# Two layers of cross-attention, experts and a ternary FFN: the order of the first group's row, statistics, magnitude and small-load pieces

### What is the reference?

```python
# x, ctx: (16, 128, 256)
x = x + _L0_xattn_ref(_layernorm(x), mask, ctx, ctx, wq, wk, wv, wo)   # keys: ctx and the projected rows
x = x + _L0_ffn_ref(_layernorm(x), ...)      # 16 routed experts, 2 of them a row, and 2 shared ones
x = x + _L1_xattn_ref(_layernorm(x), ctx, ...)   # 16 heads, 4 key/value heads, rotary positions
x = x + _L1_ffn_ref(_layernorm(x), W_up, W_gate, W_down)   # ternary weights

def _L0_xattn_ref(x, mask, k_cache, v_cache, wq, wk, wv, wo):
    q, k_new, v_new = (einsum('bsd,ed->bse', x, w) for w in (wq, wk, wv))
    k, v = concatenate([k_cache, k_new], 1), concatenate([v_cache, v_new], 1)
    attn = softmax(einsum('bqd,bkd->bqk', q, k) / sqrt(256))
    return einsum('bqd,ed->bqe', einsum('bqk,bkd->bqd', attn, v), wo)
```

### Which lines change?

The statistics of a group become a piece of their own (stat), apart from its normalisation (rows0). In the first group, the rows of group 0 are normalised ahead of the statistics of group 1, and the key copies (k) and the row maxima of the scores (s) of group 0 come ahead of the statistics of group 2, which now stand behind group 0's output projection (o). The magnitudes stand at other places of the list, and scales stands behind the scores of group 1. The loads of chunk 7, of ctx of group 1 and of x of group 2 are issued ahead of a set of small loads for the second layer, and x of group 3 behind three small ones; the two bias loads get a semaphore of their own.

```diff
--- before.py
+++ after.py
@@ -115,8 +115,8 @@
 
 def front():
 
-    p = [("rows0", 0), ("xt", 0), ("q", 0), ("rows0", 1), ("mags", 0), ("k", 0), ("mags", 1), ("mags", 2), ("s", 0), ("mags", 3)]
-    mags = {(0, "v"): (4,), (0, "pt"): (5, 6), (0, "q"): (7, 8)}
+    p = [("stat", 0), ("rows0", 0), ("xt", 0), ("q", 0), ("stat", 1), ("rows0", 1), ("k", 0), ("mags", 0), ("s", 0), ("mags", 1)]
+    mags = {(0, "xt"): (2,), (0, "v"): (3,), (0, "pt"): (4,), (0, "at"): (5,), (0, "k"): (6, 7), (0, "o"): (8,)}
     high = {(0, "kv1"): (0,), (1, "pt"): (1,), (1, "k"): (2,), (1, "kv1"): (3,), (2, "pt"): (4,), (2, "k"): (5,), (3, "pt"): (6,),
             (3, "route"): (7,)}
     sent = {(2, "pt"): (0,), (2, "k"): (1, 2), (2, "kv1"): (3,), (3, "pt"): (4,), (3, "at"): (5,), (3, "gates"): (6,),
@@ -128,11 +128,11 @@
         later += [("xt2", g - 1)] if g else []
         later += [("at", g)]
         later += [("k", g + 1)] if g + 1 < NG else []
-        later += [("scales",)] if g == 0 else []
         later += [("route", g - 1), ("gates", g - 1)] if g else []
         later += [("o", g)]
-        later += [("rows0", g + 2)] if g + 2 < NG else []
+        later += [("stat", g + 2), ("rows0", g + 2)] if g + 2 < NG else []
         later += [("s", g + 1)] if g + 1 < NG else []
+        later += [("scales",)] if g == 0 else []
         ranked = [("rank", g - 1)] if g else []
         if g + 1 < NG:
             later += [("rows1", g), ("kv1", g), ("split_keys", g)] + ranked
@@ -516,7 +516,7 @@
         filled = {name: sem(f"filled_{name}") for name in sorted(set(RING.counter.values()))}
         emptied = {st: sem(f"emptied_{st}") for st in RING.stages}
         x_in, ctx_in, ctxT_in = sems("x_in", NG), sems("ctx_in", 2), sems("ctxT_in", 2)
-        w_attn0, w_attn0v, w_small = sem("w_attn0"), sem("w_attn0v"), sem("w_small")
+        w_attn0, w_attn0v, w_small, w_biases = sem("w_attn0"), sem("w_attn0v"), sem("w_small"), sem("w_biases")
         w_queries = sem("w_queries")
         w_chunk = sems("w_chunk", CHUNKS)
         consts, zeroed, pads = sem("consts"), sem("zeroed"), sem("pads")
@@ -625,21 +625,21 @@
             for dst, src in ((wv0, "wv0"), (wo0, "wo0")):
                 sp.dma_start(dst, a[src].rearrange("(b p) e -> p b e", p=P)).then_inc(w_attn0v, 16)
             load_ctx(0)
-            sp.dma_start(gb[:], a["gb"]).then_inc(w_small, 16)
-            sp.dma_start(ub[:], a["ub"]).then_inc(w_small, 16)
+            sp.dma_start(gb[:], a["gb"]).then_inc(w_biases, 16)
+            sp.dma_start(ub[:], a["ub"]).then_inc(w_biases, 16)
             load_chunk(6)
             load_ctxT(1)
+            load_chunk(7)
+            load_ctx(1)
+            load_x(2)
             for dst, src in ((wk1, "wk1"), (wk1r, "wk1r"), (wv1, "wv1"), (bk1, "bk1"), (rope, "rope")):
                 sp.dma_start(dst[:], a[src]).then_inc(w_small, 16)
             sp.dma_start(bv1[:], a["bv1"].broadcast_to([P, KV * HD])).then_inc(w_small, 16)
-            load_chunk(7)
-            load_ctx(1)
-            load_x(2)
             load_chunk(8)
-            load_x(3)
             sp.dma_start(wa[:], a["wa"].rearrange("(b p) e -> p b e", p=P)).then_inc(w_small, 16)
             sp.dma_start(b2[:], a["b2"]).then_inc(w_small, 16)
             sp.dma_start(iota_e[:], a["iota"].broadcast_to([P, E])).then_inc(w_small, 16)
+            load_x(3)
             for c in range(3):
                 load_chunk(c)
 
@@ -1232,7 +1232,7 @@
 
             def kv1(g):
                 if g == 0:
-                    pe.wait_ge(w_small, 16 * 11)
+                    pe.wait_ge(w_small, 16 * 9)
                 room("k1", g)
                 for r, w in enumerate((wk1, wk1r)):
                     for j in range(GB):
@@ -1505,10 +1505,6 @@
                 mean_and_variance(0, g)
 
             def rows0(g):
-                if g == 0:
-                    statistics0(0)
-                if g + 1 < NG:
-                    statistics0(g + 1)
                 normalise(0, g, xn0[g % 2])
 
             def k(g):
@@ -1563,7 +1559,7 @@
                 third, m = divmod(c, 3)
                 if first:
                     dve.wait_ge(zeroed, 2)
-                    dve.wait_ge(w_small, 16 * 11)
+                    dve.wait_ge(w_biases, 16 * 2)
                     for n, bias in enumerate((gb, ub)):
                         dve.tensor_reduce(mags6[:, 4 + n:5 + n], bias[:], AX.X, ALU.max, apply_absolute_value=True)\
                             .then_inc(mags_done, 1)
@@ -1607,7 +1603,7 @@
             def kv1(g):
 
                 if g == 0:
-                    dve.wait_ge(w_small, 16 * 11)
+                    dve.wait_ge(w_small, 16 * 9)
                     dve.wait_ge(pads, 2)
                 else:
                     dve.wait_ge(k_split, g)
@@ -1960,7 +1956,7 @@
                                                  scalar=ffn_c[:, 3:4], in1=acc[:, j, :], op0=ALU.mult, op1=ALU.add)\
                             .then_inc(emptied["down4"], 1)
 
-            does = dict(rows0=rows0, k=k, s=s, v=v, pt=pt, o=o, rows1=rows1, mags=magnitudes, scales=scales, kv1=kv1, gates=gates,
+            does = dict(stat=statistics0, rows0=rows0, k=k, s=s, v=v, pt=pt, o=o, rows1=rows1, mags=magnitudes, scales=scales, kv1=kv1, gates=gates,
                         spot=spots, turned=turned, total=totals, starts=starts, blocks=blocks, tails=tails, pos=positions, hidden=hidden, split=split,
                         evict=evict, wsum=total_of_weights, quant=quant, combine=combine, rows2=rows2, q1r=q1, max=maxima, msplit=split_maxima, mt=mt, inv=inverses, o1s=o1, rows4=rows4,
                         xt4=xt4, prod=ffn, down4s=down4)
```

### What does the profiler show before the change?

The page is one execution under the profiler, slowest core; times in us unless marked ns, Lnnn a source line. Parts: engine busy times, 40 slices in busy tenths (PEclk is TensorE's granted clock), DMA queues, the critical chain, the costliest instruction groups (busy, mean ns, idle before and its releaser), DMA issues. The chain is left out here.

```text
span 744.0 us, 11855 instructions
## 1 busy us (share of the span) xinstructions
PE 547.4 (74%) x4251; PEld 319.4 (43%) x4251; DVE 469.7 (63%) x1072; ACT 324.1 (44%) x486; POOL 265.8 (36%) x330
## 2 busy tenths in 40 slices
PE   2498999867887677562767684797774788776987
PEld 1276778744566566340222231234231353222454
DVE  2488486575557567579758874666774756870442
ACT  1023663524436465310235442454653538757522
POOL 3003666876300000436471345623543141021423
PEclk9799999976969989875677678699997999989999
DMA  9960511443335757344172104711035200101100
GB/s 266 299 172 28 181 67 45 109 118 129 92 66 143 198 150 201 104 68 73 35 132 47 32 24 82 137 17 45 4 69 104 28 17 31 24 12 33 33 29 28
DMA packets 92796, 64.60 MB, mean 87 GB/s; under 512 B 44081, under 2 KB 86723, under 8 KB 91779
## 3 DMA queue, kind: packets, MB, share of 16 engines
q1 hardware_dynamic: 87827, 54.78, 30.1%
q0 software_dynamic: 4096, 8.69, 4.5%
q10 hardware_dynamic: 816, 0.39, 0.5%
HBM read 31.00 MB, written 20.19 MB: 69 GB/s over the span
## 5 line engine op out<-in xcount | busy, mean ns | idle before, releaser
L1899 DVE TENSOR_REDUCE M<-ps 128x2 f32<-128x512 f32 x256 | 163.7, 683 | 69.0 <-PE ps L1141 68.0
L1080 ACT ACTIVATE RW<-ps 128x1024 f32<-128x1024 f32 x128 | 128.1, 1025 | 159.7 <-PE ps L1141 159.5
L1141 PE MATMUL ps<-RS 128*128 128x128 f16 (+3 forms) x912 | 92.9, 262 | 26.4 <-issue 15.6
L1141 PEld LDWEIGHTS ps<-RS 128*128 128x128 f16 (+1 forms) x912 | 79.8, 127 | 40.1 <-issue 24.4
L1141 PE MATMUL ps<-RW,Vs 128*32 128x256 f32 x1024 | 80.8, 441 | 8.1 <-ACT wqkvo L1100 7.1
L1141 PE MATMUL ps<-RS,RW 48*128 48x256 bf16 (+1 forms) x448 | 57.9, 309 | 25.6 <-DVE M L1899 19.3
L916 POOL DMA_INDIRECT RW<-expert_scratch,pos x32 | 30.9, 966 | 117.5 <-DMA expert_scratch<-RS 108.4
L958 POOL TENSOR_TENSOR RS<-RS,RW 128x512 f16<-128x512 f32 x32 | 36.6, 1156 | 61.6 <-ACT RW L1126 61.6
L1141 PE MATMUL ps<-tmp,xrow 48*128 48x256 bf16 x256 | 30.8, 324 | 35.9 <-DVE M L1899 30.2
L1141 PE MATMUL ps<-RW,RS 50*128 50x512 bf16 (+1 forms) x224 | 42.6, 371 | 16.1 <-DMA RW<-mrows 8.5
L1141 PEld LDWEIGHTS ps<-RS,RW 48*128 48x128 bf16 (+1 forms) x448 | 30.7, 104 | 53.2 <-DVE M L1899 26.7
(11 more groups left out here) (244 smaller groups left out, 962.6 us busy)
## 6 DMA issues: line engine op xcount, KB each, us to landing
expert_scratch<-RS SPq DMA_DIRECT2D x24, 256.0 KB, 2.7
RW<-in_wg SPq DMA_DIRECT2D x6, 384.0 KB, 6.1
RW<-in_wu SPq DMA_DIRECT2D x6, 384.0 KB, 6.3
RW<-in_w SPq DMA_DIRECT2D x3, 768.0 KB, 7.2
q_scratch<-RS SPq DMA_DIRECT2D x12, 192.0 KB, 2.6
acc<-in_x SPq DMA_DIRECT2D x4, 512.0 KB, 7.8
RS<-in_ctxT SPq DMA_DIRECT2D x8, 256.0 KB, 4.5
RS<-in_ctx SPq DMA_DIRECT2D x4, 512.0 KB, 5.6
```

The costliest lines, as they stand in the source:

```text
L1080: act.activation(PT[:, k, :, :].rearrange("p i k -> p (i k)"), tile("st", n, 2), ACT.Exp, scale=float(HD) ** -0.5)\
L1141: return pe.matmul(out, lhsT, rhs, start=first, stop=last)
L1899: dve.tensor_reduce(M[:, 2 * p + kv // 2, at:at + 2], tile("smax", 2 * n + i).rearrange("p (a b) -> p a b", a=2), AX.X, ALU.max).then_inc( ...
```

### How long did it take before?

| | us |
|---|---|
| median of 3 runs | 746.71 |
| lowest, highest | 744.7, 747.57 |
| span of the profiled execution | 744.0 |
| PE busy in it | 547.4 (74%) |
| DVE busy | 469.7 (63%) |
| ACT busy | 324.1 (44%) |
| POOL busy | 265.8 (36%) |

### What was expected?

In the first group VectorE, itself paced by the load queue, was taken to set the pace; the second layer's key eviction would start 8.5 to 10.5 us earlier, most of that lasting to the end: 737.5 us, range 731.5 to 743.

### What happened to the run time?

Slower: a run takes 1.4% more time than it did.

The changed kernel took 754.35 us (median of 4 runs, 751.41 to 758.36) against 746.29 us for the kernel before beside it: ratio 1.0139, 95% interval 1.0094 to 1.0184, so slower, though by less than 2%. The profiled execution has a span of 752.6 us against 744.0. Busy times hardly moved on VectorE (471.4 us) and GpSimd (265.5); TensorE was busy 5.0 us longer (552.4) with the same 4251 matmuls. So the difference is waiting and slower matmuls, not more work.

A forecast was written before the change was run, and what follows sets the result against it.

The forecast's parts named there:

- the sum behind the second-last weight magnitude: VectorE, first group: 19.7 us from that magnitude's wait to the second layer's key eviction, starting at 63 to 65 us.
- The first half: First group's start: without the 13.56 us input wait on their path, first scores come near 20 us, 15 us earlier.
- the rival that chunks land no earlier: Load queue, last weight chunks: landing no earlier than before, eviction starts at 71.8 us, 1.8 us remain, 745 us.
- The way to slower that I gave: Copies wait behind late chunks on VectorE, TensorE idles at half clock, routing loses more: 751 us; chance of slower 0.05.
- The lead: Second layer's key eviction starts 8.5 to 10.5 us earlier than 73.56 us, and most of that lasts to the end.

### Why was the prediction wrong?

I expected 737.5 us and a faster kernel; it took 754.35 us, and the kernel before 746.29.

**The cause of the loss** is the place of scales, the piece that makes the common scales of the weights; it now stands behind the scores of group 1. Scales needs a maximum across partitions on GpSimd, and GpSimd idles on both sides of it: 5.83 us ahead of the reduction, and 6.76 us after it before the next instruction. No instruction fills these two stretches, and the records of changed configuration stand at their starts. That both belong to the reduction is shown by the runs with a constant in its place. In both orders the records at these lines and the stretch behind are gone, and the next row factors start 0.07 us after the constant's start (59.63 and 58.14 us); in the new order the stretch ahead is gone too (0.07 us from the last magnitudes to the constant). What GpSimd does in the stretches was not shown. The kernel before has the same records. What passes ahead of its reduction lay inside 43.8 us of idle GpSimd, and the stretch behind it (6.88 us) under VectorE's scales and output projection, so VectorE waited only 0.57 and 0.37 us. The changed list puts row factors (by which rows are normalised) directly ahead of the reduction, and row factors that VectorE needs at once directly behind it. Moving scales alone in the old order made that kernel 1.84% slower (interval 0.98 to 2.69%). Putting scales back in the new order, or replacing the reduction there with a constant, brought the time to that of the kernel before (ratios 1.0004 and 0.9993).

**The step that failed** is the sum behind the second-last weight magnitude. From there to the second layer's key eviction (VectorE's step that takes its keys out of PSUM) I took VectorE's stretch of the old order, 19.7 us with two magnitudes added, as if it kept its length with scales elsewhere. From the magnitude at 47.31 us it was 29.1 us to the key eviction (76.39 us). Waits for GpSimd account for the 9.4 us too many: 3.58 us for the reduction, 5.38 us for the row factors behind it, and 1.47 us for those of group 2, whose statistics now stand directly ahead of their use. The old stretch held 0.57 and 0.37 us of such waits. I read VectorE's order and put GpSimd at nothing: the 6.9 us of idle time ahead of GpSimd's next row factors stood in the trace of before, as did the 43.8 us ahead of its reduction.

**The first half was right in direction.** The first scores came at 23.05 us, not near 20, and 12 us earlier than before; the full clock returned there (1.00 instead of 0.52, and 3.69 us instead of 6.00). Of the chunks, the second-last was there at 47.3 us, where I had estimated 43 to 45 by holding traffic at 325 GB/s; it was 285 and 308 GB/s from 20 to 40 us, and 227 from 40 to 50 us. So the rival that chunks land no earlier (52.1 us) did not come true, and late chunks cost VectorE only waits of 0.35 to 1.85 us.

**The way to slower that I gave** named late chunks, TensorE idling and half the clock. The last two came, but by another cause, so that its 751 us lie near the measured time is luck: TensorE idled 12.53 us for the key eviction that stood behind the two longer waits. The normalisation of group 0 behind its attention was 2.84 us late, and the profiled span ended 8.6 us late. TensorE's slower matmuls and idle time account for the difference. From 70 to 80 us it was busy 2.64 us at a granted clock of 0.50, eight matmuls took 5.56 us instead of 3.70, and the next group's first matmuls of the second layer's keys started 4.7 us late (100.54 us against 95.83). Behind them it waited 1.11 us for rows and 0.67 us for ScalarE, and 16 matmuls took 6.46 us instead of 3.62; from 100 to 120 us the mean granted clock was 0.83, where before it was 1.00. The value projection of group 2 then started 8.8 us late (114.56 us against 105.80). The granted clock was 0.50 at the end of the idle stretch and behind it (70 to 80 us), and 1.00 in the window from 90 to 100 us; that the idle time set it was not shown.

**The lead does not last either.** I expected the key eviction 8.5 to 10.5 us earlier, and most of that to reach the end. With scales put back, the eviction came 6.1 us earlier (67.49 us) and the value projection of group 2 2.9 us earlier: TensorE had idled 7.72 us for rows, and the stretches behind two waits ran in part at the lower clock (granted 0.79 from 60 to 70 us and 0.83 from 90 to 100 us; 4.38 and 4.59 us for 16 matmuls that took 3.62 at 1.00). With a constant in place of the reduction, the eviction also came 6.2 us earlier (67.39 us), and of that 0.1 us was left at the same projection. The timed ratios, 1.0004 (0.9953 to 1.0054) and 0.9993 (0.9959 to 1.0026), show no gain; one of up to 3 us is below what these runs tell apart. The spans of the two profiled executions, 3.1 and 3.7 us shorter than before, do not show one either, since the kernel with the constant kept no lead at 106 us.

### What carries over to other kernels?

When a piece moves in a list that all engines walk through, read the neighbours that it gets on every engine, the idle ones too: an engine that is 35% busy can hold a wait that was hidden only by its old neighbours. Idle time that the profile puts down to "issue" ahead of an instruction can be a cost that moves with the order, as the 6.88 us of the kernel before did; read what stands ahead of it in the engine's order, here the reduction, and leave that out in a run to see whether the idle time goes with it, as it did here. Put a reduction across partitions like this one where GpSimd has idle time on both sides (36.39 and 8.04 us with scales put back) and nobody waits for its next result.

### What did the runs show of the hardware that was not expected?

GpSimd idled longer behind the reduction than ahead of it: 6.76 us after it in the changed kernel, 6.88 us in the kernel before and 7.86 us with scales moved alone, against 5.83 us going in. A reduction of 0.40 us so kept GpSimd for 13.0 us in the changed kernel. The records ahead of the reduction stand where the GpSimd instruction before it in the program ended, not where the reduction's inputs were there: at 13.7 us in the kernel before (reduction at 57.52 us), at 30.7 us with scales moved alone (66.81 us), and at 57.1 us in the changed kernel (62.93 us). In the first two the reduction started 0.14 us after its inputs were ready, and VectorE waited 0.57 us for it; in the changed kernel these were 3.16 and 3.58 us.
